# Placing the attention values from ScalarE instead of GpSimd, and the router ahead of the softmax's normalisation, in a two-layer sandwich kernel

### What is the reference?

```python
# x: 32 x 256 x 128; the first axis is the sequence here: 32 tokens, 16 heads of 8 features
hn = layernorm(x, ln1_w, ln1_b)
q, k, v = split(hn @ in_proj_w.T + in_proj_b, 3)
probs = softmax(where(causal, q @ k / sqrt(8), -inf))
x1 = x + (probs @ v) @ out_proj_w.T + out_proj_b
hn2 = layernorm(x1, ln2_w, ln2_b)
rp = softmax(hn2 @ router_w.T)                    # 8 experts
gates = top-2 of rp, zero elsewhere
hmid = gelu(einsum('th,ehf->tef', hn2, w1))       # all experts, 256 wide
y = einsum('tef,efh->th', hmid * gates, w2)
out = x + layernorm(x1 + y)
```

### What was edited?

GpSimd no longer multiplies the turned values `v_T` with a mask into `v_x` (one operation on 128 x 2048 elements). `v_x` is set to zero once, and for each chunk ScalarE copies four groups of 32 partitions of `v_T` (32 x 512 elements each) to their places, two after the GELU of step 3 and two after that of step 4. The mask is no longer loaded. On VectorE the router's second half and gate 0 stand before the reciprocal and the normalisation, and the transpose of the values before that of the probabilities. On ScalarE the last spread of the keys comes before the GELU of step 7 instead of after it.

```diff
@@ gpsimd
             pool.memset(eps_ct[:, :], EPS)
+            pool.memset(v_x[:, :, :], 0.0)
@@ gpsimd, step
-                if i.exists():
-                    pool.wait_ge(v_turned, i.count(1, 1))
-                    wait(pool, o_ready, i.count(1, 0))
-                    pool.tensor_tensor(v_x[:, :, :].rearrange("p c (g n f) -> p (c g) n f", g=4, n=4),
-                                       v_T[:, :].rearrange("p (a f) -> p a f", f=HD2).unsqueeze(2).to_broadcast([128, 4 * CC, 4, HD2]),
-                                       vm_sb[:, 0:32].rearrange("p (n f) -> p n f", n=4).unsqueeze(1).to_broadcast([128, 4 * CC, 4, HD2]),
-                                       ALU.mult).then_inc(v_spread, 1)
@@ scalar
+            def place_values(i, heads):
+
+                act.wait_ge(v_turned, i.count(1, 1))
+                wait(act, o_ready, i.count(1, 0))
+                for n in heads:
+                    of = slice(32 * n, 32 * n + 32)
+                    act.activation(v_x[of, :, :].rearrange("p c (g n f) -> p n (c g) f", g=4, n=4)[:, n, :, :],
+                                   v_T[of, :].rearrange("p (a f) -> p a f", f=HD2), ACT.Copy).then_inc(v_spread, 1)
@@ scalar, step
+                    if k == 7 and nxt.exists():
+                        spread(nxt, 1, (3,))
                     if m.exists():
                         gelu(m, k)
+                    if k in (3, 4) and i.exists():
+                        place_values(i, (2 * k - 6, 2 * k - 5))
...
-                        for side, heads in {5: ((0, (0, 1, 2)),), 6: ((0, (3,)), (1, (0, 1, 2))), 7: ((1, (3,)),)}[k]:
+                        for side, heads in {5: ((0, (0, 1, 2)),), 6: ((0, (3,)), (1, (0, 1, 2)))}[k]:
@@ vector, step
                         dve.tensor_reduce(p_sum..., AXIS_X, ALU.add).then_inc(p_step, 1)
+                    if k == 1 and m.exists():
+                        router_math(m, 1)
+                        gate(m, 0)
+                    if k == 1 and i.exists():
                         dve.wait_ge(p_step, i.count(4, 1))
                         dve.reciprocal(p_inv[:, :, :], p_sum[:, :, :]).then_inc(p_step, 1)
...
-                    if k == 1 and m.exists():
-                        router_math(m, 1)
-                    if k >= 1 and m.exists():
+                    if k >= 2 and m.exists():
                         gate(m, k - 1)
@@ vector, step, k == 2
+                        dve.wait_ge(v2_ready, i.count(1, 1))
+                        wait(dve, v_spread, i.count(4, 0))
+                        dve.transpose(v_T[:, :], bank[BANK["v"]][:, :]).then_inc(v_turned, 1)
                         dve.wait_ge(p_step, i.count(4, 3))
                         wait(dve, o_ready, i.count(1, 0))
                         dve.transpose(p_T..., p_exp...).then_inc(p_step, 1)
-                        dve.wait_ge(v2_ready, i.count(1, 1))
-                        wait(dve, v_spread, i.count(1, 0))
-                        dve.transpose(v_T[:, :], bank[BANK["v"]][:, :]).then_inc(v_turned, 1)
@@ tensor, step, k == 5
-                        pe.wait_ge(v_spread, i.count(1, 1))
+                        pe.wait_ge(v_spread, i.count(4, 4))
```

More of the change, by code:

```diff
@@ L639, in __init__ @@
         self.hm_sb = sb("hm_sb", [128, 2, 4])
-        self.vm_sb = sb("vm_sb", [128, D])
         self.m32_f = sb("m32_f", [128, 16, ROWS])
@@ L648, in load @@
                          (self.bin_sb[:, :], n["b_in2"]), (self.ln_sb[:, :], n["ln_cols"]), (self.win_sb[:, :], n["w_in2"]),
-                         (self.vm_sb[:, :], n["value_mask"]), (self.bo2_sb[:, :], n["b_out2"]), (self.wo2_sb[:, :], n["w_out2"]),
+                         (self.bo2_sb[:, :], n["b_out2"]), (self.wo2_sb[:, :], n["w_out2"]),
                          (self.router_sb[:, :], n["router"]), (self.tri_sb[:, :, :], n["tri"]), (self.w1_sb[:, :, :], n["w1"]),
@@ L654, in wait_loaded @@
     def wait_loaded(self, engine):
-        engine.wait_ge(self.loaded, 16 * 13)
+        engine.wait_ge(self.loaded, 16 * 12)
 def second_part(nc, x1, out, weights):
@@ L672, in second_part @@
         router_sb, w1_sb, w2_sb, id_sb = weights.router_sb, weights.w1_sb, weights.w2_sb, weights.id_sb
-        hm_sb, vm_sb, m32_f, tri_sb = weights.hm_sb, weights.vm_sb, weights.m32_f, weights.tri_sb
+        hm_sb, m32_f, tri_sb = weights.hm_sb, weights.m32_f, weights.tri_sb
         w1_hl = sb("w1_hl", [D, 2, EXPERTS, FF], F32R)
@@ L864, in step @@
                     pool.tensor_tensor(root1[:, 6, :], root1[:, 5, :], root1[:, 1, :], ALU.mult).then_inc(ln1_root, 1)
-                if i.exists():
-                    pool.wait_ge(v_turned, i.count(1, 1))
-                    wait(pool, o_ready, i.count(1, 0))
-                    pool.tensor_tensor(v_x[:, :, :].rearrange("p c (g n f) -> p (c g) n f", g=4, n=4),
-                                       v_T[:, :].rearrange("p (a f) -> p a f", f=HD2).unsqueeze(2).to_broadcast([128, 4 * CC, 4, HD2]),
-                                       vm_sb[:, 0:32].rearrange("p (n f) -> p n f", n=4).unsqueeze(1).to_broadcast([128, 4 * CC, 4, HD2]),
-                                       ALU.mult).then_inc(v_spread, 1)
-                if nxt.exists():
                     pool.wait_ge(ln1, nxt.count(3, 3))
@@ L933, in step @@
                                        scale=ln_sb[:, 0:1]).then_inc(hn_copied, 1)
-                    if k >= 5 and nxt.exists():
-                        for side, heads in {5: ((0, (0, 1, 2)),), 6: ((0, (3,)), (1, (0, 1, 2))), 7: ((1, (3,)),)}[k]:
+                    if k in (5, 6) and nxt.exists():
+                        for side, heads in {5: ((0, (0, 1, 2)),), 6: ((0, (3,)), (1, (0, 1, 2)))}[k]:
                             spread(nxt, side, heads)
@@ L1254, in host_layouts @@
         "head_masks": one_if(np.stack([(part % 32 // HD2)[:, None] == np.arange(4), (part // 32)[:, None] == np.arange(4)], 1)),
-        "value_mask": one_if((part // 32)[:, None] == (np.arange(D) % 32 // HD2)[None, :]),
         "mask32": np.tile(np.where(np.arange(ROWS)[None, :] > (part % ROWS)[:, None], np.float32(MASKED), np.float32(0))[:, None, :], (1, 16, 1)),
```

### What does the profiler show before the change?

The page is one execution under the profiler, slowest core; times in us unless marked ns, Lnnn a source line. Parts: engine busy times, 40 slices in busy tenths (PEclk is TensorE's granted clock), DMA queues, the critical chain, the costliest instruction groups (busy, mean ns, idle before and its releaser), DMA issues. The chain is left out here.

```text
span 1906.0 us, 47539 instructions
## 1 busy us (share of the span) xinstructions
PE 1678.4 (88%) x14562; PEld 1398.1 (73%) x14578; DVE 1459.1 (77%) x5196; ACT 1155.9 (61%) x3361; POOL 1031.5 (54%) x1271
## 2 busy tenths in 40 slices
PE   5899999999999999999999972788889898888897
PEld 3777777777777787777777752677778777777776
DVE  4777787777777778777787745778788888888865
ACT  2777777776777777777777751444554555444442
POOL 1766666666666666666666642444444455444432
PEclk8999999999999999999999986899999999999999
DMA  4323223232232322323223210000010000000000
GB/s 161 76 73 79 71 72 76 72 79 67 72 77 70 75 75 71 79 69 80 68 72 79 67 29 25 12 1 20 20 30 17 17 17 17 17 17 17 17 24 12
DMA packets 104395, 99.51 MB, mean 52 GB/s; under 512 B 20673, under 2 KB 70722, under 8 KB 103874
## 3 DMA queue, kind: packets, MB, share of 16 engines
q1 hardware_dynamic: 103392, 96.79, 20.0%
q10 hardware_dynamic: 866, 1.26, 0.2%
HBM read 22.47 MB, written 8.39 MB: 16 GB/s over the span
## 5 line engine op out<-in xcount | busy, mean ns | idle before, releaser
L286 POOL TENSOR_TENSOR qk<-turned_ab,swapped_b 128x512 f32<-128x512 f32 x256 | 327.5, 1279 | 402.2 <-DMA swapped_b<-turned_ab 349.1
L435 DVE SCALAR_TENSOR_TENSOR turned_ab<-qk_p,bqk_sb,turn_sb 128x512 f32<-128x512 f32 x512 | 360.3, 745 | 209.8 <-PE qk_p L534 184.4
L354 ACT ACTIVATE probs<-scores,neg_max 128x256 f32<-128x256 f32 (+1 forms) x1024 | 416.0, 424 | 21.3 <-DVE neg_max L446 20.0
L340 ACT ACTIVATE probs_T<-turned_p 128x768 f32<-128x768 f32 x256 | 208.0, 813 | 233.1 <-PE turned_p L582 233.1
L446 DVE CUSTOM_DVE_ANT_0 scores<-scores,mask_sb 128x256 f32<-128x256 f32 (+1 forms) x1024 | 334.5, 388 | 12.8 <-issue 6.9
L1129 PEld LDWEIGHTS down<-w_sb,mid 128*128 128x128 f32 x2048 | 252.9, 195 | 51.5 <-DVE acc L978 29.6
L1129 PE MATMUL down<-w_sb,mid 128*128 128x128 f32 x2048 | 256.3, 279 | 34.6 <-DVE acc L978 34.6
L582 PE MATMUL turned_p<-ident,probs 128*128 128x128 f32 x1536 | 222.5, 281 | 57.2 <-ACT heads_T L346 54.1
L895 ACT ACTIVATE mid<-up 128x512 f32<-128x512 f32 x256 | 149.8, 605 | 195.4 <-PE up L1120 189.9
L296 POOL TENSOR_SCALAR probs<-probs,inv 128x256 f32<-128x256 f32 x512 | 245.0, 493 | 0.0
L534 PE MATMUL qk_p<-x_hl,w_hl 128*128 128x256 f32 x1536 | 238.2, 291 | 5.2 <-DVE turned_ab L435 5.1
(11 more groups left out here) (117 smaller groups left out, 2686.5 us busy)
## 6 DMA issues: line engine op xcount, KB each, us to landing
swapped_b<-turned_ab SPq DMA_DIRECT2D x1024, 64.0 KB, 2.0
x_in<-in_x SPq DMA_DIRECT2D x32, 128.0 KB, 2.2
x_res<-in_x SPq DMA_DIRECT2D x32, 128.0 KB, 2.4
x<-x_new SPq DMA_DIRECT2D x32, 128.0 KB, 1.9
xb<-x SPq DMA_DIRECT2D x16, 256.0 KB, 2.8
xr<-x SPq DMA_DIRECT2D x16, 256.0 KB, 3.0
out<-fin SPq DMA_DIRECT2D x64, 64.0 KB, 1.7
w_sb<-in_w SPq DMA_DIRECT2D x2, 1024.0 KB, 8.1
```

Source lines behind the costliest of these rows:

```text
L286: pool.tensor_tensor(qk[row.parity][:, side, 2 * j:2 * j + 2, :], turned_ab[n % 4][:, 0, :, :], swapped_b[n % 4][:, :, :], ALU.add).then_i ...
L340: act.activation(probs_T[u % 2][:, :], turned_p[:, 0:2 * KEYS], ACT.Copy).then_inc(probsT_copied, 1)
L354: last = act.activation(probs[u % 4][:, h, at:at + keys], scores[u % 2][:, h, at:at + keys], ACT.Exp, scale=-1.0, bias=neg_max[u % 4][:, t ...
L435: last = dve.scalar_tensor_tensor(out=turned_ab[n % 4][:, :, c, :], in0=part, scalar=bqk_sb[:, col:col + 1], in1=turn_sb[:, side, :, :], o ...
```

### How long did it take before?

| | before |
|---|---|
| time, median of 3 | 1893.94 us (1892.58 to 1898.22) |
| the profiled execution's own time | 1907.83 us |
| its span in the trace | 1906.0 us |
| PE (TensorE, matmul) busy | 1678.4 us (88%) |
| DVE (VectorE) busy | 1459.1 us (77%) |
| ACT (ScalarE) busy | 1155.9 us (61%) |
| POOL (GpSimd) busy | 1031.5 us (54%) |

### Did it help?

New time over old: 0.9693, so faster.

The kernel after takes 1836.1 us (median of four, 1831.53 to 1844.56) against 1895.16 us before: a ratio of 0.9693, 95% interval 0.9654 to 0.9732, 59 us less. The prediction said 1846 us, between 1826 and 1868.

The account below looks back on a forecast made before the run. The prediction took TensorE to carry the chain in the second part, standing still twice per chunk for VectorE; 3.3 us saved in each of 15 chunks gives 49 us, hence 1846 us, between 1826 and 1868, faster at 0.93.

Parts of the forecast that it names:

- the two engines hold each other up, for 3.3 us per chunk: VectorE's scalings to y run while GpSimd spreads the values; without that, y and z end some 3.3 us sooner per chunk.
- TensorE's wait for gate 0 and its wait for z overlap and don't add: Second part: TensorE waits 2.64 us for gate 0, 2.06 for z; cutting both starts the transposes some 3.3 us sooner.
- four operations of about 0.8 us on ScalarE fall into its waits and count nothing: ScalarE's four added operations, about 0.8 us each, fall into its waits for TensorE and are counted as nothing.
- the sum is 15 x 3.3 = 49 us: Second part: 3.3 us saved per chunk over 15 chunks, 49 us in all.
- gate 2, which the prediction held in place: VectorE's work before gate 2 stays the same, so gate 2 still ends near 1321.4 us.
- fewer waits ahead of half-clock stretches may give some us more: Fewer waits ahead of the half-clock stretch (granted 0.50 for 4.3 us) may give some us more; later waits may take some back.

### Why was the prediction right?

The main cause is that VectorE no longer stands still beside GpSimd. Before, GpSimd spread the values (4.55 us) while VectorE made the next chunk's normalised input, and the first of four scalings stood until the spreading ended. In the full-clock chunk of before that was read, this one scaling took 3.79 us, from 1583.87 to 1587.66 us, and the spreading ended at 1587.58; the other three took 0.33 us each. So the mean of 1157 ns before is made of one long scaling and three ordinary ones; after, every one takes about 0.34 us. With an idle copy of the old spreading put back on GpSimd, one that nobody on the path waits for, the scalings took 1154 ns again on average, a chunk 42.3 us instead of 38.95, and the kernel 1903.4 us beside a before of 1890.9, where the kernel after took 1836.1 beside 1895.2. The Trainium skill, "SBUF — State Buffer", section "SBUF: two separate sides", says that one port pair is shared by GpSimd and by VectorE operations that run in a two-port mode or have two inputs in SBUF, and that whichever starts first gets it for the whole instruction while the other fully blocks. The trace agrees: the scaling that began 0.84 us after the spreading ended 0.08 us after it. Which of the two kinds of operation a scaling is, no run here shows.

Point by point:

- That the two engines hold each other up, for 3.3 us per chunk: right. From the start of y to the end of z it was 5.59 us before (1583.87 to 1589.46) and 2.13 after, 3.46 us less; with the idle spreading back the period rose by 3.35.
- That TensorE's wait for gate 0 and its wait for z overlap and don't add: right that cutting one alone lengthens the time spent elsewhere. With the router moved alone a chunk gained 0.5 us, though the wait for gate 0 fell from 2.4 to 0.7 us, because TensorE then waited 3.5 us for z. With ScalarE placing the values in the old order it gained 1.4 us of the 2.2 that the wait for z had taken. But cutting both was not enough either: with both, and the probabilities still turned ahead of the values, a chunk gained 1.8 us, no more than the two alone, because a wait for a GELU took their place. Only with the values turned first did it gain 3.8.
- That four operations of about 0.8 us on ScalarE fall into its waits and count nothing: this is the step that was too simple, though it hardly shows in the sum. They take 628 ns each, but the GELU of step 4 stands behind the first two, and TensorE's wait for GELUs grew from 0.4 to 0.9 us per chunk. It stayed that small only because the values are turned ahead of the probabilities, a part of the change that the prediction did not price: with that order undone TensorE waited 2.7 us there, a chunk took 41.0 us instead of 38.95, and the kernel 1870.65 us beside a before of 1900.87. For the prediction this was luck: it gave no reason why that wait should stay small.
- That the sum is 15 x 3.3 = 49 us: the term was too small. The period fell from 42.8 to 38.95 us, 3.85 us. On VectorE the stretch from the start of the softmax's sum (1569.48 and 1529.32 us) to the end of z fell from 19.98 to 16.16 us, 3.82 us. Of this 3.46 are in y and z, and 0.36 in gate 2, which the prediction held in place: it ended 14.47 us after the start of the sum before, and 14.11 after.
- That fewer waits ahead of half-clock stretches may give some us more: they do in the traces. The 14 periods after the first of the second part took 616.1 us before, 17 us more than 14 at full clock, and 13 of these lie in chunks with a granted clock of 0.93 to 0.96; after, they took 546.7 us, 1.4 us more than 14 of 38.95, and none has a granted clock below 1.00. The timed executions of before were 12.7 us below the profiled one, so how much of this is in the 59 us stays open.

That 15 x 3.85 = 57 us comes so close to the 59 us measured is in part chance. The two profiled executions lie 73 us apart: the 14 periods account for 69, what follows the last chunk's multiplication took 71.9 us before and 63.4 after, 8.5 us less, which no term counts, and the start and first period of the second part take back 5.

It is not settled why the router's move alone made the timed kernel 0.6% slower when its full-clock chunks were 0.5 us shorter. The two profiled executions don't show it: they took 1907.7 us with that move and 1907.8 before. With only that move, 11 of 14 periods were 1.4 us and more above the full-clock one; before, 7 of 14 were. The traces offer a reading. Before, some half-clock stretches fell behind the wait for gate 0, where the wait for z still lay ahead and took them up: one such chunk took 42.77 us with a granted clock of 0.96. With one long wait at z there is no later wait to take them up. How many stretches of either kind other executions of before hold, no trace shows.

A late z costs its delay when VectorE itself makes it late, too: 2.28 us of idle work on VectorE ahead of it made the period 2.2 us longer. In the kernel after z is ready only 0.14 us before TensorE comes to it, so there is no room for more.

### What carries over to other kernels?

Where a short operation on VectorE takes three times as long on average as its twin of the same shape, look at the single instructions, since one of four may hold the whole loss, and at what GpSimd runs in the same microseconds: here moving that work to another engine was worth its whole overlap, 3.5 us a chunk, though the idle copy shows that nobody need wait for its result. When a wait is cut, look for the next one: here two parts alone gave 1.4 and 0.5 us a chunk and both together 1.8, since a wait for ScalarE took over, and 3.8 once that was cut too. Before work goes to an engine with spare time, see which operation of that engine will stand behind it, and bring its input forward first.

### What did the runs show of the hardware?

GpSimd was held up by VectorE, too. Before, a product of 128 x 4 elements on GpSimd took 1793 ns on average: 13 of 16 began while VectorE multiplied the probabilities and took 2084 to 2267 ns, the other three 199 to 284 ns. After, with that multiplication elsewhere, the average was 234 ns. One such pair of the kernel before:

```profile
1572.36 2.29 DVE L1048 TENSOR_TENSOR p_exp<-p_exp,p_inv 128x2048 f32<-128x2048 f32 x1
...
1572.62 2.08 POOL L858 TENSOR_TENSOR root<-mv,root 128x4 f32<-128x4 f32 x1
```

It ends at 1574.70 us, 0.05 us after the multiplication. Not every operation of VectorE was held: the gate, which has one input in PSUM, took 1.08 us in both kernels, and in the chunk of before that was read it ran from 1582.87 us, almost wholly beside the spreading that began at 1583.03.

Half-clock stretches had two prices here. The chunk of before from 1657.93 us took 1.56 us more than one at full clock, with a granted clock of 0.96 and the slow matmuls behind the wait for z. Here is one with the same granted clock that cost nothing:

```profile
1444.04:1486.81 42.77, 38.81 (x370) 33.98 (x370) 37.29 (x101) 21.98 (x32) 20.01 (x15) 0.96 0.07 18
```

```profile
1450.71 3.34 PE L1129 MATMUL down<-w_sb,mid 128*128 128x128 f32 x16 [2.68 <-DVE acc L978]
...
1461.37 0.65 PE L1137 MATMUL bank<-id_sb,z 128*128 128x128 f32 x4 [0.62 <-DVE z L965]
```

The pass behind the wait for gate 0 took 3.34 us instead of the 2.05 in the full-clock chunk, and the wait for z that follows was 0.62 us instead of 2.2: the next wait had paid for it.
